# Relational graph convolution on one core: scatter steps of five edge tiles instead of one

### What is the reference?

```python
def _rgcn_conv(x, src, dst, et, basis, comp, root, bias):
    W = jnp.einsum('rb,bio->rio', comp, basis)
    xw = jnp.einsum('ni,rio->nro', x, W)
    msgs = xw[src, et]
    seg = dst * N_REL + et
    summed = jax.ops.segment_sum(msgs, seg, num_segments=N_NODES * N_REL)
    cnt = jax.ops.segment_sum(jnp.ones((msgs.shape[0],), x.dtype), seg, num_segments=N_NODES * N_REL)
    mean = summed / jnp.maximum(cnt, 1.0)[:, None]
    agg = mean.reshape(N_NODES, N_REL, HIDDEN).sum(axis=1)
    return agg + x @ root + bias
h = x
for l in range(N_LAYERS):
    h_new = _rgcn_conv(h, src, dst, et, basis[l], comp[l], root[l], bias[l])
    h = jax.nn.relu(h_new) + h
return layernorm(x + h)
```

### Which lines change?

A step becomes one pair of a pack of five tiles (640 edges) and a block of 128 nodes. There are 313 packs and, with the empty ones at the end, 416 steps a layer. A step copies five tiles of rows at once on ScalarE, without a scale. VectorE compares 640 keys' columns at once (five tiles by 128) and multiplies the one-hots by the weights in a second instruction, in place in SBUF. TensorE runs five products that are summed in one PSUM tile, and VectorE adds that tile once. One-hots, rows and PSUM tiles have four places each. Tables by step have five keys and five weights each, so they are gathered with 4 pairs of indirect DMAs in place of 13. Landings are passed on in groups of ten tiles, with at most twenty gathers in flight; SyncE reads its table entries for half a ring at once. The gathers of the edges' rows stay one for each tile.

```diff
+    PACK = 5
+    PACK_EDGES = PACK * R
+    PACKS = -(-TILES // PACK)
+    FULL_PACKS = E // PACK_EDGES
+    assert FULL_PACKS == PACKS - 1
...
-    BATCH = 8
-    BATCHES = -(-(TILES + WINDOWS - 1) // BATCH)
-    GROUPS = -(-BATCHES * BATCH // P)
+    TURN = 8
+    TURNS = -(-(PACKS + WINDOWS - 1) // TURN)
+    STEPS = TURNS * TURN
+    GROUPS = -(-STEPS // P)
     RING = 100
     HALF = RING // 2
-    FLIGHT = 10
-    GROUP = 5
+    FLIGHT = 20
+    GROUP = 10
     LAG = RING - FLIGHT
+    IN_RING = RING // PACK
...
-    TROWS = -(-TILES // P)
-    TLAST = TILES - (TROWS - 1) * P
+    TROWS = -(-PACKS // P)
+    TLAST = PACKS - (TROWS - 1) * P
...
-    UNROLL = 6
+    HOTS = 4
+    assert TURN % HOTS == 0
...
-        relnorm = sb("relnorm", [P, 2, GROUPS * P])
+        relnorm = sb("relnorm", [P, 2, PACK, STEPS])
...
-        onehot = sb("onehot", [P, 2 * BATCH, P])
-        S = sb("S", [P, 2, BATCH * P])
-        rows = sb("rows", [P, 2 * BATCH, P])
+        onehot = sb("onehot", [P, HOTS * PACK, P])
+        S = sb("S", [P, 2, 8 * P])
+        rows = sb("rows", [P, HOTS * PACK, P])
+        misc = rows
...
 
             pool.wait_ge(sched_ready, 1)
             with nc.allow_non_contiguous_dma(reason="tables by step"):
-                g.dma_start(tile_step[OFF0:OFF0 + TROWS * P, :].rearrange("(t j) a -> t (j a)", j=P), sched_i[:]
+                g.dma_start(pack_step.rearrange("(t j) a -> t (j a)", j=P), sched_i[:]
                             ).then_inc(tables_out, 16)
-                g.dma_start(step_tile.rearrange("(g p) c -> p g c", p=P), stile[:]).then_inc(tables_out, 16)
+                g.dma_start(step_pack.rearrange("(g p) c -> p g c", p=P), stile[:]).then_inc(tables_out, 16)
                 g.dma_start(step_col.rearrange("(g p) a -> p (g a)", p=P), scol[:]).then_inc(tables_out, 16)
 
             pool.wait_ge(pairs_ready, 1)
-            for half, (of_tiles, of_edges) in enumerate(((keys, key), (counts, count))):
-                flat = of_tiles.rearrange("t k -> (t k)")
+            for half, (of_packs, of_edges) in enumerate(((keys, key), (counts, count))):
+                flat = of_packs.rearrange("t k -> (t k)")
                 g.dma_start(flat[0:E].rearrange("(p c) -> p c", p=ROWS), of_edges).then_inc(pairs_out, 16)
                 g.dma_start(flat[E:].rearrange("(a c) -> a c", a=1), pad_row[:, half, :]).then_inc(pairs_out, 16)
             pool.wait_ge(pairs_out, 64)
             for k in range(GROUPS):
                 if k >= 2:
                     pool.wait_ge(pair_got[k % 2], 32 * (k // 2))
-                for half, of_tiles in enumerate((keys, counts)):
-                    g.indirect_dma_start(out=pair_in[:, k, half], out_offset=None, in_=of_tiles,
+                for half, of_packs in enumerate((keys, counts)):
+                    g.indirect_dma_start(out=pair_in[:, k, half], out_offset=None, in_=of_packs,
                                          in_offset=bass.IndirectOffsetOnAxis(ap=idxg[:, k:k + 1], axis=0)
                                          ).then_inc(pair_got[k % 2], 16)
 
...
                         pass
                     elif isinstance(t, int) and t == 0:
                         if slot >= FLIGHT:
-                            pool.wait_ge(L.landed, slot + GROUP - FLIGHT)
+                            pool.wait_ge(L.landed, (slot + GROUP - FLIGHT) // PACK)
                     else:
-                        pool.wait_ge(L.landed, t * RING + (slot + GROUP - FLIGHT))
+                        pool.wait_ge(L.landed, t * (RING // PACK) + (slot + GROUP - FLIGHT) // PACK)
                         pool.nop(nofuse=True)
                     gather(L, slot, idx[0:R, slot // HALF, slot % HALF:slot % HALF + 1])
 
...
-            def pass_on(L, i, n, free, landings):
-
-                if free:
-                    _, done = nc.values_load_multi_w_load_instructions(
-                        tile_step[bass.ds(i - LAG + OFF0 + 1, FLIGHT), :].rearrange("(k g) a -> a k g", g=GROUP)[:, :, GROUP - 1],
-                        engines=[mybir.EngineType.SP], min_val=1, max_val=GROUPS * P,
-                        skip_runtime_bounds_check_because=TRUE_BY_SCHEDULE)
-                for k in range(0, n, GROUP):
-                    of = min(GROUP, n - k)
-                    if free:
-                        sp.wait_ge(L.weighted, done[k // GROUP] & COUNT_BITS)
-                        sp.nop(nofuse=True)
-                    sp.wait_ge(L.got[k // GROUP], landings * GROUP - 16 * (GROUP - of))
-                    sp.sem_inc(L.landed, of)
+            def done_by(first, n):
+
+                return nc.values_load_multi_w_load_instructions(
+                    pack_step[bass.ds(first + 1, n * (GROUP // PACK)), :].rearrange("(k g) a -> a k g", g=GROUP // PACK)[
+                        :, :, GROUP // PACK - 1], engines=[mybir.EngineType.SP], min_val=1, max_val=STEPS + 1,
+                    skip_runtime_bounds_check_because=TRUE_BY_SCHEDULE)[1]
+
+            def pass_on(L, block, landings, n, done):
+
+                if done is not None:
+                    sp.wait_ge(L.taken, done & COUNT_BITS)
+                    sp.nop(nofuse=True)
+                sp.wait_ge(L.got[block % 2], landings * (16 * GROUP) - 16 * (GROUP - n))
+                sp.sem_inc(L.landed, -(-n // PACK))
 
             def turn(L, t, reload=(True, True), first=False):
+                per_half, per_turn = HALF // GROUP, RING // GROUP
                 for half in range(2):
-                    for k in range(HALF // FLIGHT):
-                        at = half * HALF + k * FLIGHT
-                        landings = 16 * (t * (RING // FLIGHT) + (at // FLIGHT + 1))
-                        if first and at == LAG:
+                    for k in range(per_half):
+                        block = half * per_half + k
+                        if first and block * GROUP == LAG:
                             sp.wait_ge(tables_out, 48)
-                        pass_on(L, t * RING + at, FLIGHT, not first or at >= LAG, landings)
+                            done = done_by(0, per_turn - block)
+                        elif k == 0 and not first:
+                            done = done_by(t * (RING // PACK) + (half * HALF - LAG) // PACK, per_half)
+                        free = not first or block * GROUP >= LAG
+                        pass_on(L, block, t * (per_turn // 2) + block // 2 + 1, GROUP,
+                                done[block - LAG // GROUP if first else k] if free else None)
                     if reload[half]:
                         load_idx(L, 2 * t + 2 + half, half)
...
                 with sp.Fori(1, ROUNDS - 1) as t:
                     turn(L, t)
                 turn(L, ROUNDS - 1, reload=(False, False))
-                for i in range(0, REST, FLIGHT):
-                    pass_on(L, ROUNDS * RING + i, min(FLIGHT, REST - i), True, 16 * ((ROUNDS * RING + i) // FLIGHT + 1))
+                blocks = -(-REST // GROUP)
+                done = done_by((ROUNDS * RING - LAG) // PACK, blocks)
+                for k in range(blocks):
+                    pass_on(L, k, ROUNDS * (RING // GROUP // 2) + k // 2 + 1, min(GROUP, REST - k * GROUP), done[k])
                 if L.n == 0:
 
                     load_idx(layers[1], 0, 0)
...
                 scale_diag(n)
             keep_w(2)
             keep_w(3)
-            for k in range(GROUPS):
-                act.wait_ge(table_turned, k + 1)
-                s.activation(relnorm[0:R, :, k * P:(k + 1) * P], bank[6 + k % 2][0:R, 0:2 * P].rearrange("p (t s) -> p t s", t=2),
+            for q, (g, half, lo, hi) in enumerate(table_parts):
+                act.wait_ge(table_turned, q + 1)
+                m = steps_of(g)
+                s.activation(relnorm[0:R, half, lo:hi, g * P:g * P + m],
+                             bank[6 + q % 2][0:R, 0:(hi - lo) * P].rearrange("p (k s) -> p k s", s=P)[:, :, 0:m],
                              ACT.Copy).then_inc(table_kept, 1)
             for c in range(CHUNKS):
                 start_agg(layers[0], c)
 
-            def weigh_batch(L, b, u, late):
+            def take(L, i):
 
                 _, v = nc.values_load_multi_w_load_instructions(
-                    step_tile[bass.ds(b * BATCH, BATCH), :].rearrange("(a s) c -> a (s c)", a=1),
-                    engines=[mybir.EngineType.Activation], min_val=0, max_val=(RING - 1) * P,
+                    step_pack[bass.ds(i * TURN, TURN), :].rearrange("(a s) c -> a (s c)", a=1),
+                    engines=[mybir.EngineType.Activation], min_val=0, max_val=(RING - PACK) * P,
                     skip_runtime_bounds_check_because=TRUE_BY_SCHEDULE)
-                for k in range(BATCH):
-                    if k % 4 == 0:
-                        act.wait_ge(L.landed, v[2 * (k + 3)] & COUNT_BITS)
+                for u in range(TURN):
+                    if u % 2 == 0:
+                        act.wait_ge(L.landed, v[2 * (u + 1)] & COUNT_BITS)
```

(208 more changed lines are left out.)

7 lines of the change are left out of this document (3 added, 4 removed).

### Where does the old version spend its time?

The page is one execution under the profiler, slowest core; times in us unless marked ns, Lnnn a source line. Parts: engine busy times, 40 slices in busy tenths (PEclk is TensorE's granted clock), DMA queues, the critical chain, the costliest instruction groups (busy, mean ns, idle before and its releaser), DMA issues.

```text
span 4399.5 us, 53285 instructions
## 1 busy us (share of the span) xinstructions
PE 2109.3 (48%) x8413; PEld 1686.8 (38%) x8413; DVE 1671.9 (38%) x4647; ACT 1417.9 (32%) x4065; POOL 3020.2 (69%) x3194
## 2 busy tenths in 40 slices
PE   7984444444444443444498444344444443334336
PEld 4453333333333333333344333333333333333336
DVE  6624333333333333333311333333333333333335
ACT  6662222222222222222266222222222222222225
POOL 0267777777777777777702777777777777777775
PEclk9985555555555555555599555555555555555557
DMA  6932222222222222222175222222222221222224
GB/s 228 321 99 53 53 53 53 53 53 53 53 53 53 53 53 53 53 53 53 50 286 201 53 53 53 53 53 53 53 53 53 53 53 53 53 53 53 53 53 137
DMA packets 180986, 337.44 MB, mean 77 GB/s; under 512 B 64632, under 2 KB 104616, under 8 KB 180932
## 3 DMA queue, kind: packets, MB, share of 16 engines
q0 software_dynamic: 101488, 209.20, 18.2%
q1 hardware_dynamic: 53472, 114.78, 7.1%
q10 hardware_dynamic: 25972, 12.87, 1.1%
HBM read 225.40 MB, written 111.23 MB: 77 GB/s over the span
## 4 chain that ended last, share of the span: by engine, by line
POOL 55%; issue 32%; PE 8%; DMA 2%; DVE 2%; POOLq 0%; ACT 0%; SPq 0%; DVEq 0%; ACTq 0%
POOL ring L332 55%; PE bank L623 7%; DMA ring<-products,idx 1%; DVE aggT L783 1%; DMA aggT<-dst 1%; DMA products<-ring 0%; POOLq L348 0%; DVE aggT L888 0%; PE bank L736 0%; DVE W L278 0%; PE bank L737 0%; PE bank L713 0%; PE bank L598 0%; DMA onehot<-x 0%; DMA ring<-products,idx_rest 0%
## 5 line engine op out<-in xcount | busy, mean ns | idle before, releaser
L332 POOL DMA_INDIRECT ring<-products,idx x3000 | 2833.3, 944 | 1112.0 <-issue 907.2
L713 PE MATMUL bank<-onehot,rows 128*128 128x128 f32 x6656 | 1615.8, 426 | 2234.9 <-ACT rows L548 2177.0
L713 PEld LDWEIGHTS bank<-onehot,rows 128*128 128x128 f32 x6656 | 1422.9, 318 | 2428.1 <-issue 2282.6
L548 ACT ACTIVATE rows<-ring,relnorm 128x128 f32 x3328 | 1049.2, 389 | 2798.1 <-SPq L435 2531.9
L888 DVE TENSOR_TENSOR aggT<-aggT,bank 128x128 f32 x3328 | 952.1, 286 | 1391.7 <-PE bank L713 1060.2
L878 DVE TENSOR_TENSOR onehot<-bank,relnorm 128x512 f32<-128x512 f32 x832 | 572.5, 688 | 1209.8 <-issue 912.5
L623 PE MATMUL bank<-W,hT 128*128 128x512 f32 (+1 forms) x784 | 343.3, 597 | 9.7 <-ACT ring L503 4.5
L503 ACT ACTIVATE ring<-bank 128x512 f32<-128x512 f32 x392 | 233.3, 597 | 119.2 <-PE bank L623 110.9
L623 PEld LDWEIGHTS bank<-W,hT 128*128 128x128 f32 (+1 forms) x784 | 148.3, 191 | 190.4 <-issue 180.2
L332 POOL DMA_INDIRECT ring<-products,idx_rest x126 | 119.0, 945 | 38.4 <-issue 38.4
L312 POOL DMA_DIRECT2D tile_step<-sched_i x1 | 0.9, 872 | 84.3 <-DVEq L857 84.3
(11 more groups left out here) (119 smaller groups left out, 382.1 us busy)
## 6 DMA issues: line engine op xcount, KB each, us to landing
products<-ring SPq DMA_DIRECT2D x194, 512.0 KB, 2.6
ring<-products,idx POOLq DMA_INDIRECT x3000
S<-x ACTq DMA_DIRECT2D x24, 256.0 KB, 4.5
onehot<-x ACTq DMA_DIRECT2D x24, 256.0 KB, 3.9
out<-S SPq DMA_DIRECT2D x24, 256.0 KB, 3.5
ring<-products,idx_rest POOLq DMA_INDIRECT x126
idx<-idxT SPq DMA_DIRECT2D x60, 25.0 KB, 1.8
onehot<-basis SPq DMA_DIRECT2D x2, 512.0 KB, 6.1
```

Source lines behind the costliest of these rows:

```text
L332: g.indirect_dma_start(out=ring[0:R, slot * P:(slot + 1) * P], out_offset=None, in_=products[L.n], in_offset=bass.IndirectOffsetOnAxis(ap= ...
L548: s.activation(rows[0:R, u % 2 * BATCH + k, :], ring[0:R, bass.ds(v[2 * k + 1], P)], ACT.Copy, scale=relnorm[0:R, 1, bass.ds(b * BATCH + k ...
L713: last = t.matmul(bank[2 * (u % PB) + k // 4][:, k % 4 * P:(k % 4 + 1) * P], rows[0:R, at, :], onehot[0:R, at, :], start=True, stop=True)
```

### How long did it take before?

| what | value |
|---|---|
| median of 3 runs | 4404.27 us (4400.6 to 4408.01) |
| the profiled execution | 4401.74 us, span 4399.5 us |
| GpSimd (POOL) busy | 3020.2 us, 69% |
| TensorE matmul (PE) busy | 2109.3 us, 48% |
| VectorE (DVE) busy | 1671.9 us, 38% |
| ScalarE (ACT) busy | 1417.9 us, 32% |
| chain that ended last | POOL 55%, issue 32%, PE 8% |
| DMA | 337.44 MB, mean 77 GB/s |
| granted TensorE clock, mean | 0.599 of full speed |

### What did the forecast say?

GpSimd's descriptor generation was taken as the bound: 3126 gathers at 1.248 us, 3901 of 4404 us, unchanged. Adding 15 us of drain a layer, 30 in all, gave 4434 us, range 4412 to 4470.

### What happened to the run time?

Run time went up by 4.5%.

The kernel with the change takes 4601.8 us (median of 8 runs, 4598.71 to 4608.8) against 4405.7 us before, beside which it ran. The ratio is 1.0448 (95% interval 1.0437 to 1.0459): 4.5% slower. The profiled execution took 4582.0 us, some 17 us less than the quickest of the other runs of this kernel, so the parts that are read from its trace explain 4582 and not all of 4602.

What follows compares the result with a forecast made beforehand.

Steps and rivals of the forecast that it cites:

- all the new work lies beside the gathers: Gather stage: changed additions, copies, products and VectorE work run beside 3126 unchanged gathers at 1.248 us, 3901 us, winning nothing.
- the drain at the end of each layer: After each layer's last gather: about eight steps plus some 3 us of backlog, +15 us a layer, +30 in all.
- its rival: Gather stage: the new multiplication, both inputs in SBUF, holds GpSimd up; 224 us, 4658 us in all; one chance in twelve.
- the mean loss of 0.27 us: Gather stage: cost per 0.82 us multiplication at a random moment of a 1.25 us period, 0.66 x 0.41; 832 of them.
- gathers don't change in number or index: Gather stage: the change leaves the 3126 gathers, one index each, as they are.
- no other engine becomes the limit: Gather stage: VectorE needs some 2.3 us a step and products 2.4, against 4.7 us of gathers.
- Its make-up: After each layer's last gather: about eight steps, six empty, 2.3 us of VectorE each, near 19 us; backlog some 3 us.
- The prologue "wins nothing": Prologue: fewer table gathers, 8 for 26, end before the products do, so they save no time.

### Why was the prediction wrong?

- The range (4412 to 4470 us) missed by 132 us; the direction, slower, was right. The step that failed is the sentence that all the new work lies beside the gathers, which left them at 1.248 us from one start to the next, 3901 us in all. The main cause of the measured 4.5% is the new multiplication of one-hots by weights, the one VectorE instruction in the gather stage that reads both inputs from SBUF. In the changed kernel all 397 gathers that started 0.05 to 0.65 us into its 0.83 us were held until it ended. With one input of the same multiplication taken from PSUM (column numbers in place of one-hots, so for the time alone) the kernel took 4427.8 us in place of 4601.8, and the mean gather went back from 994 to 944 ns. The forecast had "slower" from the drain at the end of each layer; that and the earlier start come to 26 of the 181 us between the two profiled spans, so the right direction says little for it.
- This is traced from both sides. In the changed kernel 428 of 3126 gathers were longer, by 156.9 us in all, which is the difference of the two profiled spans with and without the PSUM input (4580.1 - 4424.3 = 155.8). In the kernel before, moving one input of the comparison from PSUM to SBUF cost 67.2 us (4402.2 to 4469.4), with 67.6 us of stretched gathers. So what stalls is neither the pack nor the length of VectorE's work nor its writes.
- The prediction had this mechanism as its rival, with 0.27 us for each of 832 multiplications, 224 us on top of the 4434 forecast, and one chance in twelve. The mechanism was real and its size too large: 157 us of stretched gathers in the trace, some 170 us by the times. The oversized term is the mean loss of 0.27 us, which took a gather to lose all that is left of the multiplication. A held gather still had 0.81 of its 0.944 us to run, so it loses 0.13 us less; with 0.82 - 0.13 = 0.69 us in both factors the same sum is 0.55 x 0.345 x 832 = 158 us, an estimate from these rows. The chance of one in twelve was the larger error. VectorE's additions had one input from PSUM (aggT and bank) and its comparisons too (bank and relnorm), so the gather stages of the profile before held no case of two inputs in SBUF. Their 3126 undisturbed gathers were evidence for the old operands alone, and there was none for odds of eleven to one. The prologue of the same profile even had a sign against them (timeline of the kernel before):

```profile
196.88 0.22 DVE L865 TENSOR_SCALAR aggT<-aggT 128x128 f32<-128x128 f32 x1
196.91 1.00 POOL L327 DMA_INDIRECT aggT<-keys,idxg  x1 [0.57 <-DMA aggT<-counts,idxg]
```

  Nine of the 26 gathers of tables there started 0.03 us after this instruction of VectorE, lasted 1.00 to 1.01 us, and ended 0.82 us after it. It reads a single tensor, in SBUF, and writes SBUF; which other instructions of VectorE do the same was not looked into.
- By the Trainium skill ("SBUF — State Buffer", section Who interferes with whom) a VectorE instruction with two SBUF inputs contends with a GpSimd instruction that reads SBUF and not with one that only writes it. The measured 994 ns against 944 agree with the first half of that rule, if this gather counts as one that reads: it takes its 128 indices from the tile idx in SBUF. The prediction named both halves and did not ask which of them a gather falls under.
- That gathers don't change in number or index, and that no other engine becomes the limit, was right: without the multiplication's second SBUF input each layer's gathers took 1951 us, as before (1952), and in the changed kernel GpSimd waited 3.0 us in all for free places in the ring of gathered tiles.
- The drain behind each layer's last gather was forecast at 15 us more a layer, and it was: the stretches behind the gathers grew by 14.4 and 17.2 us, and the idle time of GpSimd ahead of the relu by 15.4 (9.43 to 24.81). Its make-up was not as forecast. A step took 1.9 us and not 2.3, and 4.5 us went by from the start of ScalarE's last copies to VectorE's next comparison, in "issue" behind the loads of the turn's columns, which the forecast had left out. Two errors cancelled, so its 15 us were in part luck. This drain is what remains with the contention taken away: 4427.8 us, close to the forecast 4434, was reached by the kernel with the PSUM input.
- The prologue "wins nothing" was off by 5.5 us: the first gather started at 234.53 and not at 240.00. With the weights put back into ScalarE's copies it started at 237.94; why the two differ stays open.

### What carries over to other kernels?

Before giving VectorE new work beside a GpSimd-bound stream of indirect DMAs, count its SBUF inputs: with two, an instruction of 0.82 us held a gather up by as much as 0.66 us; with one of them in PSUM these runs show no hold-up. A single input is no promise by itself, as the instruction of 0.22 us in the prologue shows. Look for gathers longer than the rest anywhere in the profile, the prologue too. Busy shares don't reveal it, as GpSimd was 69% busy before and after, while the mean length of the same instruction moved from 944 to 994 ns; an operand that seems placed oddly, such as column numbers copied to PSUM, may be what keeps the limit where it is. Larger steps move work off engines that weren't the limit, and pay for it in a coarser end of every stage: packs of five cost 17 us (4419.4 against 4402.2) even with the multiplication taken out.

### What did the runs show of the hardware?

- An indirect gather on GpSimd can be held back only at its start. It ended 0.81 us after the VectorE instruction that held it, out of 0.944 us undisturbed, so about 0.13 us of it lie ahead of the point where it is held. A gather that had begun 0.25 us before a multiplication ran through in 0.94 us, and so did the others, 478 in all, that were under way when one began. Of the 203 that started in its first 0.05 us 173 did so too. By the Trainium skill ("GPSIMD Engine Reference", section Key points) GpSimd shares its SBUF interfaces with VectorE, with contention by instructions with two SBUF inputs. That it is the read of the indices that waits fits both, but no run took the indices away, so it is argued and not shown.
- It works the other way too, and cheaply: of the 832 multiplications 173 lasted 0.86 to 0.90 us in place of 0.83, when a gather started in their first 0.05 us and ran through, and their mean was 840 ns against 825 ns with an input from PSUM.
- The cost isn't proportional to the number of such instructions: 832 of 0.69 us in the kernel before cost 68 us of stretched gathers, 832 of 0.83 us in the changed kernel 157 us, 1664 of them 265 us.
